# Four message-passing layers with attention: sums divided bank by bank, two folds' ends moved, the bias of v added by TensorE and v copied out by ScalarE

## The chip, the cores and the metric

The kernel runs on one core of a Trainium2 chip. The time is that of one execution on the device, in microseconds (us). A core has TensorE (PE), VectorE (DVE), ScalarE (ACT), GpSimd (POOL) and the queue engine SyncE (SP). Each works through its own list of instructions in order, and they wait for each other with semaphores.

## The reference

There are 8 graphs of 1024 nodes with 128 features. Each graph goes through four layers; each one is `x = x + layer(relu(layernorm(x)))`:

```
L0: for each node the maximum over its first 25 neighbours' rows, then relu([h, agg] @ W + b)
L1: h = x @ W; e = relu(f_src + f_dst); softmax over the neighbours; elu(att @ h)
L2: the same with a leaky relu (0.2) and no elu
L3: 8 heads of width 16: q, k, v = x @ W.T + b; softmax(q k / 4) over the neighbours; (w @ v) @ Wo.T + bo
```

The neighbours are those of a dense 1024x1024 integer adjacency matrix per graph. The biases of L0 and L3 are not zero.

## The kernel before, in words

The kernel writes out every engine's list by hand. The five programs follow the same order: `first(0, 1)`, then `both(g, par, g + 1, g + 2)` for the graphs 0 to 7, of which graphs 1 to 4 are the body of a hardware loop. In `both` the layers L1 to L3 of graph g are computed. Beside them, in gaps, stands work for two other graphs: `beside(what, ...)` does a piece of L0 of graph a = g + 1, and `ahead(what, ...)` makes the neighbour lists of graph n = g + 2. In graph 6 there is no n, in graph 7 neither a nor n. `late` is 1 in graph 0 alone, whose neighbour's L0 is one tile further back.

A tile is 128 nodes (T = 8 tiles). L0 of tile t is this chain. POOL gathers 25 rows per node (`gather`). DVE takes their maximum (`fold_rows(g, t, part)`, parts 0, 1 and 2, which `reduce_rows` calls in turn; the last instruction of part 2 frees the gathered rows). PE transposes the result (`agg_T`), ACT copies it (`evac_agg`), PE multiplies (`agg_out`), and DVE adds it to x (`finish_rows`, L737), which raises the count `abank_dve` by one. All of this goes through one PSUM bank, ABANK. So `agg_T(a, t)` waits until `abank_dve` has reached `of(a, t)`, that is until `finish_rows` of the tiles before it is done. `Count.of(g, n)` is g times the steps per graph plus n.

The attention layers L1 and L2 (`l` = 0 and 1 in the code) run like this. Normalised rows are transposed (`trans_x`, L1735). `add_rows` (L1745) makes the target terms. `add_max` on DVE takes eight masked maxima (L800) and then seven small steps that end in c (L819). PE transposes c (`c_rows`, L1778), DVE copies it (`add_row`, L824), and then per tile PE adds mask and c into PSUM, DVE adds and takes the maximum (L836), ACT takes the exponential, and PE weighs (L1796). The eight tiles of sums lie in three PSUM banks (`ADD_TILES` = tiles 0 to 2, 3 to 5, 6 and 7). `add_out` divides them (L849 reciprocals, L857 or L871 multiplies) and gives the next x, whose layernorm follows on DVE.

L3 begins with `qkv`: PE makes q, k (L1853, L1855) and v (L1858). ACT and DVE split q and k in three bf16 parts (L1305, L1311, L881, L887). DMAs stack the parts, 9 by SP and 3 by ACT for head 0, then `first_scores` (L1875) and `head_max` (L915) begin. DVE adds the bias to v on the way out of PSUM (L900).

PE fills waits with `keep_going(bank, n, c0)`: n matmuls (L1719) whose result nobody reads. What matters below is what stands in PE's list:

```
                keep_going(3, 36)
                trans_x(g, 1)
                add_rows(g, 1)
                add_proj(g, 1)
                add_sources(g, 1)
                add_colsum(g)
                if not late:
                    beside(agg_T, 2)
                add_attend(g, 1, lambda jt: listed(1, jt))
                ...
                qkv(g)
                beside(agg_T, 4 - late)
                keep_going(OUTB, 26)
                first_scores(g, lambda: beside(empties, g))
```

`add_attend(g, 1)` begins with the masks of tiles 0 and 1, `empty_sums(0)`, then `listed(1, -1)`, then `keep_going(ABANK, 24, 2 * P)`, and only then `c_rows`. `listed(1, -1)` is `agg_out(a, 2)`; in graph 0 it is a wait for `abank_dve.of(a, 2)` instead.

Of the kernel before, what the change touches and what calls it, by code (L numbers as in the profile page):

```python
# [58 lines left out]
CH_C = 1 + 6  # L59
LN_STEPS = 4 + 3 * NEWTON + 1  # L60
# [28 lines left out]
def not_first(g):  # L89

    return not isinstance(g, int) or g > 0
# [18 lines left out]
def build(nc, x, adj, W0, b0, W1, a1, W2, a2, Wq, bq, Wk, bk, Wv, bv, Wo, bo, out):  # L110
    ctx = ExitStack()
    with ctx:
# [22 lines left out]
        bcol = sb("bcol", [P, 2])  # L135
        bcol3 = sb("bcol3", [P, 2, 4], BF16)
        brow3 = sb("brow3", [3, 2, C], BF16)
# [6 lines left out]
        bvb = sb("bvb", [P, C])  # L144
# [180 lines left out]
        ch_y = count("ch_y", 3 + 1)  # L325
# [46 lines left out]
        def _(sp):  # L372
            row = lambda v: v.rearrange("(a n) -> a n", a=1)
# [8 lines left out]
                (bvb[:, :], row(bv).broadcast_to([P, C])), (bcol[:, 1:2], col(bo)),  # L382
# [130 lines left out]
        def _(dve):  # L513
# [29 lines left out]
            def prepare_weights():  # L543
# [13 lines left out]
                V.tensor_copy(brow3[:, :, :], bankb(3)[0:3, 0:2 * C].rearrange("p (t n) -> p t n", t=2)).then_inc(bias_rows, 1)  # L557
# [282 lines left out]
            def add_out(g, l):  # L840

                ch = Chain(ch_y, g, 3 * l)
                pvs = []
                for n, (t0, t1) in enumerate(ADD_TILES):
                    dve.wait_ge(pv_full.sem, pv_full.of(g, l * len(ADD_TILES) + n + 1))
                    m = t1 - t0
                    pv = ps[:, OUTB + n, 0:m * AW].rearrange("p (t c) -> p t c", t=m)
                    pvs.append((t0, t1, pv))
# [3 lines left out]
                if l == 0:  # L852
                    dve.wait_ge(x_taken.sem, x_taken.of(g, 1))
                    if not_first(g):
                        dve.wait_ge(o_stored.sem, o_stored.before(g, 16))
                    for t0, t1, pv in pvs:
                        last = V.tensor_tensor(  # L857
                            y[:, t0 * C:t1 * C].rearrange("p (t c) -> p t c", c=C), pv[:, :, 0:C],
                            rden[:, t0:t1].rearrange("p (t a) -> p t a", a=1).broadcast_to([P, t1 - t0, C]), ALU.mult)
                    last.then_inc(ch.sem, 1)  # L860
                    dve.wait_ge(ch.sem, ch.next())
                    V.scalar_tensor_tensor(out=xB[:, :, :], in0=y.rearrange("p (t c) -> p t c", t=T), scalar=0.0,
                                           in1=xB[:, :, :], op0=ALU.max, op1=ALU.add).then_inc(ch.sem, 1)
                    dve.wait_ge(ch.sem, ch.next())
                    dve.wait_ge(ye_ready.sem, ye_ready.of(g, 1))
                    V.scalar_tensor_tensor(out=xB[:, :, :], in0=ye.rearrange("p (t c) -> p t c", t=T), scalar=1.0,
                                           in1=xB[:, :, :], op0=ALU.min, op1=ALU.add).then_inc(x_ready.sem, 1)
                else:
                    for t0, t1, pv in pvs:
                        for t in range(t0, t1):  # L870
                            last = V.scalar_tensor_tensor(out=xB[:, t, :], in0=pv[:, t - t0, 0:C],  # L871
                                                          scalar=rden[:, t:t + 1], in1=xB[:, t, :],
                                                          op0=ALU.mult, op1=ALU.add)
                    last.then_inc(x_ready.sem, 1)

            def qkv(g):
# [21 lines left out]
                dve.wait_ge(v_full.sem, v_full.of(g, 1))  # L898
                for n in range(2):
                    last = V.tensor_tensor(vaug[:, 4 * n:4 * n + 4, :, 0:D],  # L900
                                           ps[:, MXB + n, :].rearrange("p (t h d) -> p t h d", t=4, h=H),
                                           bvb[:, :].rearrange("p (a h d) -> p a h d", a=1, h=H).broadcast_to([P, 4, H, D]), ALU.add)
                last.then_inc(v_ready.sem, 1)
# [61 lines left out]
            def stages(g, par, a, n):  # L965
# [195 lines left out]
        def _(act):  # L1161
# [135 lines left out]
            def add_elu(g):  # L1297
                act.wait_ge(ch_y.sem, ch_y.of(g, 2))
                A.activation(ye, y, ACT.Exp).then_inc(ye_ready.sem, 1)

            def qk_evac(g):
# [21 lines left out]
                for part in range(1, 3):  # L1323
# [36 lines left out]
            def stages(g, par, a, n):  # L1360
# [59 lines left out]
                qk_evac(g)  # L1420
                beside(load_mask, 0)
# [132 lines left out]
        def _(pe):  # L1554
# [44 lines left out]
            for n in range(2):  # L1599
# [250 lines left out]
            def qkv(g):  # L1850
# [317 lines left out]
```

## Time and profile before

| | |
|---|---|
| median of 3 runs | 2523.57 us (2522.46 to 2524.78) |
| profiled execution, its own time | 2527.21 us |
| its span (first to last instruction) | 2525.0 us |
| mean granted TensorE clock | 0.966 |
| busy: PE, DVE, ACT, POOL | 89%, 80%, 50%, 59% |

A timeline row reads: start, duration, engine, line, operation, output <- input, shapes, how many instructions were merged, and in brackets the idle time of that engine before it with what ended it. PE means matmuls (and transposes), whose ends are modelled. PEclk is the granted TensorE clock as a share of 2.4 GHz, so 0.50 is 1.2 GHz. Graph g's L1 to L3 take some 286 us each; graph 3 begins at about 1120 us.

### The profile page before, as it was taken

The numbers are of one execution on the slowest core, as the hardware profiler recorded it, in microseconds if no ns is written. First come the engines' busy times: TensorE is split into PE (matmuls) and PEld (weight loads), VectorE is DVE, ScalarE is ACT, GpSimd is POOL, SyncE is SP. The second block draws the span as 40 slices with busy tenths as digits, with TensorE's granted clock in tenths as the row PEclk, the third lists the DMA queues.
The fourth block names the chain that finished last, engine by engine and source line by source line (L and its number), as shares of the span: only waits on it lengthen the run. The fifth ranks groups of instructions, "written<-read, shape, count | busy, mean of one in ns | idle before, by whom it ended". The sixth has DMA issues, their size and how long they took to land. (4 is left out here: it accounts for less than half of the span.)

```text
span 2525.0 us, 44434 instructions
## 1 busy us (share of the span) xinstructions
PE 2245.4 (89%) x13612; PEld 1103.2 (44%) x13628; DVE 2012.8 (80%) x6212; ACT 1265.2 (50%) x1619; POOL 1497.9 (59%) x1509
## 2 busy tenths in 40 slices
PE   5896989978898898989899998989999998989898
PEld 2444643255432662336432563336532563346422
DVE  7889798786888888888888888888888778735763
ACT  5434336743367543673357533673357533572255
POOL 4775767777775777757675766757675777000000
PEclk9997999988999999999999999999999999999999
DMA  6762457545854567345764567445763458110100
GB/s 143 116 100 70 75 102 90 101 96 65 109 91 115 75 81 114 88 97 74 104 95 114 77 74 110 88 97 74 111 97 88 57 52 116 13 52 1 35 17 9
DMA packets 119034, 207.24 MB, mean 82 GB/s; under 512 B 40195, under 2 KB 65925, under 8 KB 118789
## 3 DMA queue, kind: packets, MB, share of 16 engines
q0 software_dynamic: 48000, 98.40, 36.3%
q1 hardware_dynamic: 60804, 71.56, 9.4%
q10 hardware_dynamic: 9984, 34.35, 4.3%
q8 instruction: 113, 1.85, 0.3%
q14 instruction: 133, 1.08, 0.1%
HBM read 170.20 MB, written 8.39 MB: 71 GB/s over the span
## 5 line engine op out<-in xcount | busy, mean ns | idle before, releaser
L500 POOL DMA_INDIRECT rows<-hscr,idx x1500 | 1496.6, 998 | 649.9 <-issue 527.4
L1350 ACT ACTIVATE U<-ps 128x1024 f32<-128x1024 f32 x512 | 521.7, 1024 | 349.0 <-PE ps L1918 326.9
L923 DVE CUSTOM_DVE_ANT_0 junk<-ps,mb 128x512 bf16<-128x512 f32 x768 | 510.8, 691 | 129.9 <-PE ps L1892 123.1
L1916 PE MATMUL ps<-U 99*128 99x512 bf16 x1024 | 391.0, 382 | 10.3 <-ACT U L1336 7.1
L1918 PE MATMUL ps<-mT,identbig 128*128 128x512 fp8e4 x1024 | 389.5, 380 | 0.0
L1892 PE MATMUL ps<-U 96*128 96x512 bf16 x768 | 293.7, 382 | 21.5 <-DVE mxp L923 9.8
L1929 PE MATMUL ps<-U,vaug 128*17 128x512 f32 x2048 | 269.6, 598 | 37.7 <-ACT U L1350 37.0
L1796 PEld LDWEIGHTS ps<-haug,U 128*128 128x128 f32 x2048 | 268.1, 204 | 3.4
L1796 PE MATMUL ps<-haug,U 128*128 128x131 f32 x2048 | 268.9, 289 | 0.0
L1719 PE MATMUL ps<-identb,onesb 128*128 128x512 bf16 (+1 forms) x1176 | 264.2, 364 | 0.0
L836 DVE SCALAR_TENSOR_TENSOR U<-U,dcs,ps 128x1024 f32<-128x1024 f32 x128 | 163.2, 1276 | 94.3 <-PE ps L1838 84.1
L1892 PEld LDWEIGHTS ps<-U 96*128 96x128 bf16 x768 | 74.1, 96 | 289.4 <-DVE mxp L923 231.5
L1916 PEld LDWEIGHTS ps<-U 99*128 99x128 bf16 x1024 | 100.1, 98 | 189.3 <-issue 82.2
L800 DVE CUSTOM_DVE_ANT_0 parts<-ps,mb 128x1024 bf16<-128x1024 f32 x128 | 149.0, 1221 | 26.1 <-PE ps L1745 12.5
L915 DVE CUSTOM_DVE_ANT_0 U<-ps,mb 128x1024 bf16<-128x1024 f32 x128 | 147.8, 1219 | 19.9 <-PE ps L1875 19.8
L1719 PEld LDWEIGHTS ps<-identb,onesb 128*128 128x128 bf16 x1176 | 112.0, 98 | 113.0 <-issue 1.2
L1294 ACT ACTIVATE U<-U,dcs 128x1024 f32<-128x1024 f32 x64 | 73.5, 1148 | 155.6 <-DVE U L836 155.5
L1918 PEld LDWEIGHTS ps<-mT,identbig 128*128 128x128 bf16 x1024 | 100.7, 98 | 88.4 <-issue 0.5
L1635 PE MATMUL ps<-U,parts 128*128 128x512 bf16 (+1 forms) x656 | 135.8, 360 | 1.2 <-issue 0.4
L1294 ACT ACTIVATE U<-U 128x1024 f32<-128x1024 f32 x64 | 67.6, 1056 | 121.6 <-DVE U L836 121.6
L1875 PE MATMUL ps<-U 96*128 96x512 bf16 x256 | 78.5, 389 | 44.8 <-DVE mxp L915 33.3
L1336 ACT ACTIVATE U<-ps 3x1024 bf16<-3x1024 bf16 x64 | 64.7, 1012 | 103.8 <-PE ps L1901 102.4
(226 smaller groups left out, 3064.7 us busy)
## 6 DMA issues: line engine op xcount, KB each, us to landing
adjk<-in_adj SPq DMA_DIRECT2D x64, 512.0 KB, 3.9
adjm<-in_adj ACTq DMA_DIRECT2D x64, 512.0 KB
rows<-hscr,idx POOLq DMA_INDIRECT x1500
U<-parts SPq DMA_DIRECT2D x744, 32.0 KB
x<-in_x SPq DMA_DIRECT2D x8, 512.0 KB
hscr<-hA SPq DMA_DIRECT2D x8, 512.0 KB
out_x<-U SPq DMA_DIRECT2D x8, 512.0 KB
U<-ones SPq DMA_DIRECT2D x64, 6.0 KB
```

What stands on the lines that cost most here:

```text
L500: pool.indirect_dma_start(out=rows[:, t % 2, k * C:(k + 1) * C], out_offset=None, in_=hscr[par][:, :], in_offset=bass.IndirectOffsetOnAxis ...
L800: V.tensor_tensor_reduce(out=junk_add[:, t % 2, :], in0=banks(MXB), in1=mb[:, t, :], scale=1.0, scalar=-HUGE, op0=ALU.add, op1=ALU.max, ac ...
L836: V.scalar_tensor_tensor(out=Z[:, jt % 2, :], in0=NS, scalar=dcs[:, 0, jt:jt + 1], in1=banks(zbank(l, jt)), op0=ALU.max, op1=ALU.add).then ...
L915: V.tensor_tensor_reduce(out=junk_first[:, v % 2, :], in0=banks(2 * (v % 2)), in1=mb[:, t, :], scale=1.0, scalar=-HUGE, op0=ALU.add, op1=A ...
L923: V.tensor_tensor_reduce(out=junk[:, n * HALF:(n + 1) * HALF], in0=ps[:, MXB + n, :], in1=mb[:, t, n * HALF:(n + 1) * HALF], scale=1.0, sc ...
L1350: A.activation(PT3[:, n % 2, 2 * m:2 * m + 2, :], ps[:, 2 * m:2 * m + 2, :], ACT.Exp).then_inc(p_ready.sem, 1)
L1719: M(ps[:, bank, c0:HALF], onesb[:, :], rhs, start=True, stop=True)
L1796: last = M(o, PT[:, jt, t * P:(t + 1) * P], haug[:, jt, :], start=(l == 0 and jt == 0 and t == t0), stop=(jt == T - 1 and t == t1 - 1))
L1892: M(ps[:, MXB + n, :], stackq[0:KQ, h, t * P:(t + 1) * P], stackk[0:KQ, h, n * HALF:(n + 1) * HALF], start=True, stop=True).then_inc(mx_fu ...
L1916: M(o, stackk[0:KS, h, k * P:(k + 1) * P], stackq[0:KS, h, ih * HALF:(ih + 1) * HALF], start=True, stop=False)
L1918: last = M(o, identbig[:, :], mT[:, k, ih * HALF:(ih + 1) * HALF], start=False, stop=True)
L1929: last = M(ps[32 * c:32 * c + VW, OUTB, :], vaug[:, k, grp * GH + c // 2, :], PT3[:, n % 2, c, :], start=(k == 0), stop=(k == T - 1), tile ...
```

## The change

Six edits; nothing else differs.

1. `add_out` divides each of the three banks as soon as it is full: reciprocal, semaphore, multiply, for one bank after the other, in place of three reciprocals, one semaphore and then all multiplies. The two waits of l = 0 stand first.
2. In the second attention layer DVE does only parts 0 and 1 of tile 3's fold ahead of `add_max(g, 1)`; part 2 and `finish_rows(a, 1)` come after it. In graph 0 only `finish_rows` moves.
3. Likewise part 2 of the next fold and `finish_rows(a, 3 - late)` come behind `qkv(g)`.
4. DVE's two additions of v's bias go.
5. PE adds that bias: two matmuls of 3 rows by 512 columns start the two banks of v, and the eight products accumulate. The bias row is made in the set-up from a column load, in place of a broadcast load.
6. ACT copies v out (`v_evac`), after its three transfers of the stack and ahead of the mask loads.

PE's list changes only inside `qkv` and in the set-up: `agg_T` and `keep_going` stand where they stood.

```diff
@@ add_out
-                ch = Chain(ch_y, g, 3 * l)
-                pvs = []
+                ch = Chain(ch_y, g, CH_Y * l)
+                if l == 0:
+                    dve.wait_ge(x_taken.sem, x_taken.of(g, 1))
+                    if not_first(g):
+                        dve.wait_ge(o_stored.sem, o_stored.before(g, 16))
                 for n, (t0, t1) in enumerate(ADD_TILES):
                     dve.wait_ge(pv_full.sem, pv_full.of(g, l * len(ADD_TILES) + n + 1))
...
-                    last = V.reciprocal(rden[:, t0:t1], pv[:, :, AW - 1])
-                last.then_inc(ch.sem, 1)
-                dve.wait_ge(ch.sem, ch.next())
+                    V.reciprocal(rden[:, t0:t1], pv[:, :, AW - 1]).then_inc(ch.sem, 1)
+                    dve.wait_ge(ch.sem, ch.next())
+                    if l == 0:
                         last = V.tensor_tensor(
...
+                    else:
+                        for t in range(t0, t1):
+                            last = V.scalar_tensor_tensor(out=xB[:, t, :], in0=pv[:, t - t0, 0:C],
...
@@ DVE stages
                 if not late:
-                    beside(reduce_rows, 3)
+                    beside(fold_rows, 3, 0)
+                    beside(fold_rows, 3, 1)
+                add_max(g, 1)
+                if not late:
+                    beside(fold_rows, 3, 2)
                 beside(finish_rows, 1, 1 - par)
-                add_max(g, 1)
                 add_row(g, 1)
...
-                beside(reduce_rows, 4 - late)
+                beside(fold_rows, 4 - late, 0)
+                beside(fold_rows, 4 - late, 1)
+                qkv(g)
+                beside(fold_rows, 4 - late, 2)
                 beside(finish_rows, 3 - late, 1 - par)
-                qkv(g)
@@ ACT
+            def v_evac(g):
+
+                act.wait_ge(v_full.sem, v_full.of(g, 1))
+                for n in range(2):
+                    last = A.activation(vaug[:, 4 * n:4 * n + 4, :, 0:D],
+                                        ps[:, MXB + n, :].rearrange("p (t h d) -> p t h d", t=4, h=H), ACT.Copy)
+                last.then_inc(v_ready.sem, 1)
...
                 qk_evac(g)
+                v_evac(g)
                 beside(load_mask, 0)
@@ PE qkv
+                for n in range(2):
+                    M(ps[:, MXB + n, :], ones3[:, 0:P], brow3[:, 2:3, :].broadcast_to([3, 4, C]), start=True, stop=False)
                 for t in range(T):
                     last = M(ps[:, MXB + t // 4, (t % 4) * P:(t % 4 + 1) * P], hT[:, t * P:(t + 1) * P], wT[:, 2, :],
-                             start=True, stop=True)
+                             start=False, stop=(t % 4 == 3))
```

## Rows read from the trace of the kernel before

**Rows 1.** The page, busy time, share of the span and instructions of each engine.

```profile
PE 2245.4 (89%) x13612; PEld 1103.2 (44%) x13628; DVE 2012.8 (80%) x6212; ACT 1265.2 (50%) x1619; POOL 1497.9 (59%) x1509
```

**Rows 2.** The waits: us in total, times, longest us.

```profile
ACT erow L1201 <- PE ps L1697: 85.2, 8, 12.8
...
PE ps L1778 <- DVE c L819: 25.3, 15, 5.2
...
PE ps L1735 <- DVE outT L778: 21.6, 16, 2.9
```

**Rows 3.** The timeline of DVE in graph 3, first `add_out`.

```profile
1159.88 0.17 DVE L849 RECIPROCAL rden<-ps 128x3 f32<-128x3 f32 x1
...
1161.17 1.35 DVE L857 TENSOR_TENSOR U<-ps,rden 128x384 f32<-128x384 f32 x3
```

**Rows 4.** The same, second `add_out`.

```profile
1215.69 0.17 DVE L849 RECIPROCAL rden<-ps 128x3 f32<-128x3 f32 x1
...
1216.98 2.16 DVE L871 SCALAR_TENSOR_TENSOR xB<-ps,rden,xB 128x128 f32<-128x128 f32 x8
```

**Rows 5.** DVE, graph 3, from the fold's part 2 to c.

```profile
1174.40 0.43 DVE L721 TENSOR_TENSOR rows<-rows 128x256 f32<-128x256 f32 x1
...
1175.36 1.22 DVE L800 CUSTOM_DVE_ANT_0 parts<-ps,mb 128x1024 bf16<-128x1024 f32 x1
...
1186.46 0.18 DVE L819 TENSOR_TENSOR c<-csc,c 128x8 bf16<-128x8 f32 x1
```

**Rows 6.** PE, graph 3, the same stretch.

```profile
1172.57 1.98 PE L1745 MATMUL ps<-outT,wdst 128*128 128x512 f32 x4
...
1179.88 0.33 PE L1683 MATMUL ps<-ident,agg 128*128 128x128 f32 x1
...
1182.67 2.79 PE L1719 MATMUL ps<-identb,onesb 128*128 128x256 bf16 x24
1186.69 0.61 PE L1778 MATMUL ps<-identb,c 128*3 128x128 bf16 x8 [1.23 <-DVE c L819]
```

**Rows 7.** PE, graph 0, the same place.

```profile
297.32 2.79 PE L1719 MATMUL ps<-identb,onesb 128*128 128x256 bf16 x24
301.65 0.61 PE L1778 MATMUL ps<-identb,c 128*3 128x128 bf16 x8 [1.54 <-DVE c L819]
```

**Rows 8.** Stretches (us, PE busy, granted clock, DMA) and PE rows after long idles.

```profile
611.22 1.02 PE L1778 MATMUL ps<-identb,c 128*3 128x128 bf16 x8 [5.21 <-DVE c L819]
...
621.00:623.00 2.00, 2.00 (x18) 0.70 0.83 37
...
519.54 1.03 PE L1955 MATMUL ps<-brow,ones 3*128 3x512 bf16 x2 [7.32 <-DVE U L953]
...
525.00:527.00 2.00, 2.00 (x13) 0.60 0.26 37
```

**Rows 9.** PE, graph 3, from v to the first scores.

```profile
1230.24 1.95 PE L1858 MATMUL ps<-wT,outT 128*128 128x128 f32 x16
...
1232.13 5.78 PE L1719 MATMUL ps<-identb,onesb 128*128 128x512 bf16 x26
1237.75 0.60 PE L1875 MATMUL ps<-U 96*128 96x512 bf16 x2
```

**Rows 10.** DVE, graph 3, the same stretch.

```profile
1229.49 2.06 DVE L881 SCALAR_TENSOR_TENSOR U<-ps,bqk,parts 128x512 f32<-128x512 f32 x3
...
1232.72 1.89 DVE L887 TENSOR_TENSOR parts<-U,parts 128x512 bf16<-128x512 f32 x3
1234.53 1.28 DVE L900 TENSOR_TENSOR vaug<-ps,bvb 128x512 f32<-128x512 f32 x2
```

**Rows 11.** PE after shorter idles: first scores of graph 4, and a transpose.

```profile
570.78 0.87 PE L1561 MATMUL ps<-identb,adjb 128*128 128x128 bf16 x8 [2.93 <-DVE key L627]
...
1526.40 0.76 PE L1875 MATMUL ps<-U 96*128 96x512 bf16 x2 [2.09 <-DMA U<-parts]
```

**Rows 12.** Groups by line: count, busy us, mean ns, idle before.

```profile
L713 DVE TENSOR_TENSOR rows<-rows 128x1536 f32<-128x1536 f32 x60 | 105.1, 1751 | 8.3 <-DMA rows<-hscr,idx 8.3
...
L1341 ACT ACTIVATE outT<-ps 128x512 f32<-128x512 f32 x32 | 19.0, 593 | 9.4 <-PE ps L1929 9.4
```

More of the change, by code:

```diff
@@ L59 @@
 CH_C = 1 + 6
+CH_Y = len(ADD_TILES) + 2
 LN_STEPS = 4 + 3 * NEWTON + 1
@@ L134, in build @@
         w0 = sb("w0", [P, 2, C])
-        bcol = sb("bcol", [P, 2])
-        bcol3 = sb("bcol3", [P, 2, 4], BF16)
-        brow3 = sb("brow3", [3, 2, C], BF16)
+        bcol = sb("bcol", [P, 3])
+        bcol3 = sb("bcol3", [P, 3, 4], BF16)
+        brow3 = sb("brow3", [3, 3, C], BF16)
         wadd = [sb("wadd1", [P, C + 2]), sb("wadd2", [P, C + 2])]
@@ L324, in build @@
         pv_full = count("pv_full", 2 * len(ADD_TILES))
-        ch_y = count("ch_y", 3 + 1)
+        ch_y = count("ch_y", CH_Y + len(ADD_TILES))
         ye_ready = count("ye_ready", 1)
@@ L372, in _ @@
         def _(sp):
-            row = lambda v: v.rearrange("(a n) -> a n", a=1)
             col = lambda v: v.rearrange("(n a) -> n a", a=1)
@@ L381, in _ @@
                 (bqk[:, 0:1], col(bq)), (bqk[:, 1:2], col(bk)),
-                (bvb[:, :], row(bv).broadcast_to([P, C])), (bcol[:, 1:2], col(bo)),
+                (bcol[:, 2:3], col(bv)), (bcol[:, 1:2], col(bo)),
             ]
@@ L556, in prepare_weights @@
                 V.tensor_scalar(wT[:, 0, :], ps[:, 0, 0:C], 0.25, None, ALU.mult)
[L557 removed]
+                V.tensor_copy(brow3[:, :, :], bankb(3)[0:3, 0:3 * C].rearrange("p (t n) -> p t n", t=3)).then_inc(bias_rows, 1)
                 V.tensor_copy(wtmp[:, :, :], ps[:, 1, 0:2 * P].rearrange("p (t n) -> p t n", t=2)).then_inc(s_setdve, 1)
@@ L847, in add_out @@
                     pv = ps[:, OUTB + n, 0:m * AW].rearrange("p (t c) -> p t c", t=m)
-                    pvs.append((t0, t1, pv))
-                    last = V.reciprocal(rden[:, t0:t1], pv[:, :, AW - 1])
-                last.then_inc(ch.sem, 1)
-                dve.wait_ge(ch.sem, ch.next())
[L852 to L856, printed above, removed]
+                    V.reciprocal(rden[:, t0:t1], pv[:, :, AW - 1]).then_inc(ch.sem, 1)
+                    dve.wait_ge(ch.sem, ch.next())
+                    if l == 0:
                         last = V.tensor_tensor(
                             y[:, t0 * C:t1 * C].rearrange("p (t c) -> p t c", c=C), pv[:, :, 0:C],
-                            rden[:, t0:t1].rearrange("p (t a) -> p t a", a=1).broadcast_to([P, t1 - t0, C]), ALU.mult)
+                            rden[:, t0:t1].rearrange("p (t a) -> p t a", a=1).broadcast_to([P, m, C]), ALU.mult)
+                    else:
+                        for t in range(t0, t1):
+                            last = V.scalar_tensor_tensor(out=xB[:, t, :], in0=pv[:, t - t0, 0:C],
+                                                          scalar=rden[:, t:t + 1], in1=xB[:, t, :],
+                                                          op0=ALU.mult, op1=ALU.add)
+                if l == 0:
                     last.then_inc(ch.sem, 1)
@@ L868, in add_out @@
                 else:
[L869 to L873, printed above, removed]
                     last.then_inc(x_ready.sem, 1)
@@ L897, in qkv @@
                 low(1, 1, 8)
[L898 to L903, printed above, removed]
             def head_max(g, grp, middle):
@@ L1297, in add_elu @@
             def add_elu(g):
-                act.wait_ge(ch_y.sem, ch_y.of(g, 2))
+                act.wait_ge(ch_y.sem, ch_y.of(g, CH_Y - 1))
                 A.activation(ye, y, ACT.Exp).then_inc(ye_ready.sem, 1)
@@ L1598, in _ @@
                 pe.transpose(ps[:, 0, n * P:(n + 1) * P], wnat[:, n, :], ident[:, :])
-            for n in range(2):
+            for n in range(3):
                 pe.transpose(bankb(3)[0:3, n * P:(n + 1) * P], bcol3[:, n, 0:3], identb[:, :])
```

1 line of the change is left out of this document (removed).

## The prediction

> **What bounds the kernel now.** I read the page's busy shares, then the list of waits, then the timelines of one graph of the steady loop (graph 3, some 286 us long) for VectorE (DVE) and TensorE (PE). PE is busy 89% of the span [rows 1], but much of that is filler: matmuls written by `keep_going` that compute nothing. The real limit of the stages touched here is one serial chain that goes to and fro between DVE, ScalarE and PE. The waits show it: PE waits for DVE's c before `c_rows` 15 times, and for DVE's normalised rows before the transposes 16 times [rows 2]. At both kinds of place a filler block ends just before the wait does. So the reader should look at two things: which DVE instruction a PE wait names, and what stands in PE's own queue behind that wait.
>
> **Dividing bank by bank** (`add_out`, twice per graph, 16 in all). Before, three reciprocals run first, then all the multiplies. In the first layer the first reciprocal starts at 1159.88 and the multiplies run 1161.17 to 1162.52 [rows 3]; 1.29 us pass before the first multiply, mostly waiting for PE's second and third bank. After, each bank is multiplied while PE fills the next. The same work end to end is 3 reciprocals of some 0.21 with their semaphore and 1.35 + 0.1 of multiplies, 2.1 us from 1159.88, so about 1162.0: 0.5 us earlier. In the second layer the first reciprocal starts at 1215.69 and the eight multiply-adds end at 1219.14 [rows 4]. With 3 x 0.21 + 2.16 + 0.1 of seams they end at 1218.6: 0.55 us earlier. PE idles 1.03 to 1.1 us behind each before the next transposes (the 21.6 us in 16 waits of [rows 2] less the last graph's), so nothing else becomes late. Sum: 8 x 0.5 + 8 x 0.55 = 8.4 us gained. Bounds: nothing (if the three extra waits eat it), and 16 x 0.95 = 15 us if the multiplies of two banks were fully hidden.
>
> **First moved fold** (`add_max` of the second layer now ahead of the fold's end and of `finish_rows(a,1)`). DVE's own gain: the moved part is 1174.40 to 1175.36 [rows 5], 0.96 us, but `add_max` can't start before PE's L1745 ends at 1174.55 [rows 6], so it starts at about 1174.7, 0.67 earlier, and c is ready at 1186.64 - 0.67 = 1185.97.
> The price is in PE's queue, which the diff leaves alone. In graphs 1 to 6, `agg_T(a, 2)` stands ahead of `add_attend(g, 1)`, and it waits for `abank_dve.of(a, 2)`: exactly the count that `finish_rows(a, 1)` gives. Before, that had been given at 1175.4, and L1683 ran at 1179.88 without a wait [rows 6]. Now it comes 1.04 us (0.96 plus a seam) after c: at 1187.0. Behind it in PE's order stand the mask matmuls, the empty sums, `agg_out(a, 2)`, 24 fillers of 256 columns, and only then `c_rows`. From L1683's start to the fillers' end that is 1179.88 to 1182.67 + 2.79 = 1185.46, so 5.6 us [rows 6], which before lay wholly beside `add_max`. Now all of it follows c. PE is idle from 1179.95 to 1187.1 and then works 5.6 us at the full clock: `c_rows` at 1192.7 in place of 1186.69, 6.0 us late.
> The idle of 7.1 us also costs clock. After idles of 5.21 us (611.22) and 7.32 us (519.54) PE came back at a granted clock of 0.50, i.e. 1.2 GHz, and returned to 2.4 GHz only after 11 and some 7 us [rows 8]. All 5.6 us at half rate would be 11.2; with a return after 7 us of it, 7 + (5.6 - 3.5) = 9.1. I take 10.0, between the two. That puts `c_rows` at 1197.1, 10.4 late. The clock would then be back for the bias and weighing matmuls, whereas the stretch behind `c_rows` of graph 1 (entered at half clock) is 1.1 us longer than that of graph 3; I give back 1.0. So +9.4 us in each of 6 graphs, 56 us. Bounds: 6.0 and 11.5 each.
> The Trainium skill ("TensorE: Matmul & The Clock Gate", Terms) prices a throttled stretch at its length times one minus the clock ratio. By that the low stretches of 7 and 11 us add 3.5 and 5.5 us to the 5.6, an estimate of 9.1 to 11.1; the sum would be 51 to 63 us in place of 56.
> Graph 0 has no such `agg_T`, but its PE list waits for the same count ahead of the 24 fillers (`jt == -1 and late`). Before, fillers ran 297.32 to 300.11 and `c_rows` at 301.65 [rows 7]. Now the fillers start at about 302.0 after 4.6 us idle, hence at half clock: 5.6 us, `c_rows` at 307.6, 6 us late (3.1 at full clock). Graph 7 has no neighbour and loses nothing. First place: 62 us.
>
> **Second moved fold** (`qkv` ahead of the fold's end and `finish_rows`; graphs 0 to 6). The DVE chain starts at 1228.6 in place of 1229.49, but ScalarE's copies pace it, and the last low part ends at about 1234.15 in place of 1234.61 [rows 10]. PE's queue again: `agg_T(a, 4)` stands behind the v matmuls and ahead of 26 fillers and the first scores, and waits for the moved `finish_rows(a, 3)`, now at 1234.15 + 1.04 = 1235.2. The fillers are 1232.13 to 1237.75, 5.62 us [rows 9]; they now run 1235.4 to 1241.0 at full clock. That is 10.8 us after the v matmuls' start (1230.24). Before, the first scores started 7.5 us after it in graph 3 and up to 10.4 in others where they waited for the stack's DMA (1526.40 is 9.8 after its 1516.64) [rows 11]; over the seven graphs, read off the same view, the mean is 9.0. So +1.8 at full clock. The idle is 2.7 us (1232.05 + 0.5 of bias to 1235.3). An idle of 2.93 us was followed by half clock (L1561's eight at 0.87 in place of 0.61), one of 2.09 by scores at 0.76 in place of 0.60 [rows 11]; so I add 1.7 for fillers at half clock in part: +3.5 x 7 = 24.5 us. Bounds 1.8 and 5 each. DVE is no cover: it can start the maxima at about 1238, and the scores come at 1242 or later.
>
> **Bias of v.** PE gets two matmuls of 3x512, 0.27 us apart at full clock by the pitch of their like, 0.5 us, which matters only where the fillers' end starts the scores (graph 7: +0.5; in the others it lies in the idle above). DVE loses two adds, 1.28 us [rows 10], from a stretch that ends waiting for scores. ScalarE gains two copies of 128x512, some 0.6 us each by the like copies of L1341 [rows 12], behind its three transfers; it waits there for PE before the empties row, 85.2 us in 8 waits [rows 2], so they cost 0. If that cover failed, mask loads and `evac_agg` would be 1.2 us later, still ahead of their users. One broadcast load becomes a column load in the set-up: 0.
>
> **Sum.** -8.4 + 62 + 24.5 + 0.5 = +78.6 us on the profiled execution's own 2527.2 us (span 2525.0 and 2.2 around it). The median of the runs is 3.6 us below that, so 2523.6 + 78.6 = 2602.
>
> **The rivals.**
> A. The same waits, but the clock stays up (the empty stretches end before it falls, or it recovers at once): 6 x 6.0 + 3.1 + 7 x 1.8 + 0.5 - 8.4 = +44, 2567. For it: graph 3's own gaps of 1 us keep it at 1.00. Against it: every idle over 3.7 us in PE's rows came back at half clock.
> B. PE's fillers all run at half clock in both places: 6 x 11.5 + 7 + 7 x 5 + 0.5 - 8 = +103, 2627. It needs recovery of 11 us each time, as at 611.
> C. Faster. The mechanism is DVE's chain alone: if the count that `agg_T` waits for is already given by an earlier `finish_rows`, PE never stops, the 5.6 us stay beside `add_max`, and what is left is 8.4 + 6 x 0.67 + some 2 us of earlier transfers, -14: 2509. It decides at whether L1683 still starts right behind the column sums. Against it: the count's definition (graph times 8 plus t) and that agg_T 2 needs exactly two. The Trainium skill ("PSUM — Partial Sum Buffer", Engine vs sequencer instructions) says that matmuls start in program order, which excludes that the fillers pass the waiting transpose; the trace has PE's rows in the order of the code.
> D. The change bites less, because later stages wait for something that the delay doesn't move (GpSimd's gathers, the stack's transfers), and half of the loss is absorbed: about +30, 2554. Against it: DVE waited for gathered rows 8.3 us in all [rows 12], and none of it in graph 3.
>
> **How the numbers follow.** Forecast (2580 to 2618) 0.68; B 0.08; A 0.15; D 0.05; C 0.04, of which 0.01 falls near no change. The 80% range takes in A's centre and the lower half of B: 2560 to 2622. Anything within 0.2% (5 us) of before can't be told from no change. Faster 0.03, same 0.01, slower 0.96.
>
> **What would show it.** PE's L1683 third in each graph should carry a wait of about 7 us for DVE's L737; 24 fillers should stand between c's last DVE row and L1778, at a granted clock near 0.5; DVE should idle some 10 us before L824 in place of 0.7; the fifth L1683 should wait some 2.7 us. PE's idle should rise by some 60 us and the mean clock fall below 0.966. If L1683 has no wait there, the forecast is wrong at its root; if it has and the time is near 2567, only the clock term is.

## The result, and the profile after

The changed kernel takes 2581.68 us (median of five runs, 2577.0 to 2588.61), the kernel before 2524.78 in the runs beside it. The ratio is 1.0228, with an interval of 1.0208 to 1.0248. That is 57 us slower. The forecast was 2602 (+78.6), its range 2560 to 2622. The direction, the place and the mechanism came as forecast. Four terms of the sum were mis-sized: three of them made the forecast too slow, and the fourth, too small, took part of that back.

The profiled execution spans 2575.2 us, 50.2 more than before, at a mean TensorE clock of 0.961 (before 0.966). In the changed file `agg_T` is L1688, `c_rows` L1783, the fillers L1724, `add_rows` L1750, `finish_rows` L736, the copy of c L823, the first scores L1882, their maxima L906, and the copying of v L1332. In the kernels of the experiments the same lines stand a few numbers higher or lower.

The page of the changed kernel, busy time and two groups (busy, mean ns, idle before and its releaser):

```profile
PE 2256.3 (88%) x13645; PEld 1101.8 (43%) x13645; DVE 2002.5 (78%) x6196; ACT 1272.9 (49%) x1635; POOL 1485.4 (58%) x1509
...
L1724 PE MATMUL ps<-identb,onesb 128*128 128x512 bf16 (+1 forms) x1176 | 279.9, 383 | 4.4 <-DVE xA L736 4.4
...
L906 DVE CUSTOM_DVE_ANT_0 U<-ps,mb 128x1024 bf16<-128x1024 f32 x128 | 147.8, 1220 | 40.9 <-PE ps L1882 40.9
```

PE's busy time is up by 11 us [rows 1] though hardly any work was added: 33 records more. A matmul at half clock counts as busy for longer: the 24 fillers of graph 3 took 2.79 us before [rows 6] and take 4.88 in the rows below. The 4.4 us ahead of fillers is graph 0, where the wait stands right ahead of them.

The list of waits of the changed kernel (us in total, times, longest us):

```profile
DVE c3row L823 <- PE ps L1783: 72.8, 10, 10.9
...
PE ps L1688 <- DVE xA L736: 63.6, 13, 12.4
...
PE ps L1783 <- DVE c L818: 10.4, 8, 3.6
```

A new line stands here: PE waits 13 times for `finish_rows`, six times for the third `agg_T` of a graph and seven times for the fifth (in graph 0 that is the fourth). The wait of `c_rows` for c, 25.3 us in 15 times before [rows 2], falls to 10.4 in 8: in the second attention layer of graphs 0 to 6 `c_rows` is late by its own queue and no longer waits for c at all. DVE in turn now waits for `c_rows`.

Where the 50.2 us lie, as differences of start times in the two traces, summed over the eight graphs (the v products are the eight that make v; before them the changed kernel has the two bias matmuls):

| stretch | before | after | difference |
|---|---|---|---|
| second `add_rows` to second `c_rows` | 116.1 | 182.3 | +66.2 |
| `c_rows` to the v products | 346.3 | 328.1 | -18.2 |
| v products to first scores | 70.4 | 81.2 | +10.7 |
| the last two together | 416.7 | 409.3 | -7.4 |
| all the rest of the span | 1992.2 | 1983.6 | -8.6 |

Graph 3 shows the first place. PE's timeline in the changed kernel:

```profile
1208.84 0.47 PE L1688 MATMUL ps<-ident,agg 128*128 128x128 f32 x1 [6.95 <-DVE xA L736]
1209.11 1.92 PE L1793 MATMUL ps<-mT,identbig 128*128 128x512 fp8e4 x4
...
1213.93 4.88 PE L1724 MATMUL ps<-identb,onesb 128*128 128x256 bf16 x24
1218.73 0.61 PE L1783 MATMUL ps<-identb,c 128*3 128x128 bf16 x8
```

DVE's timeline in the same stretch:

```profile
1207.65 0.18 DVE L818 TENSOR_TENSOR c<-csc,c 128x8 bf16<-128x8 f32 x1
1207.75 0.43 DVE L720 TENSOR_TENSOR rows<-rows 128x256 f32<-128x256 f32 x1
...
1208.50 0.28 DVE L736 SCALAR_TENSOR_TENSOR xA<-ps,x 128x128 f32<-128x128 f32 x1
1219.38 0.68 DVE L823 COPY c3row<-ps 3x1024 bf16<-3x1024 bf16 x1 [10.59 <-PE ps L1783]
```

c is finished at 1207.83. `finish_rows` ends 0.95 us later, and only then PE's third `agg_T` starts, after 6.95 us of idle. Behind it stand the masks, the sums and 24 fillers: 9.9 us until `c_rows`, where the same list took 5.6 at full clock [rows 6]. That is 10.9 us between c and its own transposes, where it was 0.05 [rows 5, 6]. The clock is in the windows of PE (window, its length, busy, granted clock, DMA share, GB/s), first after, then before:

```profile
1196.00:1204.00 8.00, 5.89 (x38) 1.00 0.31 49
1204.00:1209.00 5.00, 0.16 (x1) 0.56 0.70 39
1209.00:1219.00 10.00, 10.00 (x45) 0.54 0.92 40
1219.00:1226.00 7.00, 6.98 (x53) 1.00 0.37 97
```

```profile
1180.00:1187.00 7.00, 5.77 (x46) 1.00 0.70 45
1187.00:1190.00 3.00, 2.98 (x18) 0.80 0.99 44
1190.00:1196.00 6.00, 6.00 (x25) 0.53 0.85 37
1196.00:1204.00 8.00, 8.00 (x63) 1.00 0.52 145
```

After, TensorE stands at 1.2 GHz through nearly all of the idle and the fillers and is at 2.4 GHz when `c_rows` comes. Before, it was at full clock for c and half for some 7 us behind it, in the stretch that PE limits. So a part of the loss ahead of `c_rows` is given back behind it. The Trainium skill ("TensorE: Matmul & The Clock Gate", Terms) prices a throttled stretch at its length times one minus the clock ratio; here 10 us at 0.54 make an estimate of 4.6, and the list took 4.3 more than at full clock, so the trace agrees.

The second place, PE in graph 3 of the changed kernel:

```profile
1259.29 0.60 PE L1863 MATMUL ps<-brow,ones 3*128 3x512 bf16 x2
1259.82 2.05 PE L1865 MATMUL ps<-wT,outT 128*128 128x128 f32 x16
1264.08 0.33 PE L1688 MATMUL ps<-ident,agg 128*128 128x128 f32 x1 [2.21 <-DVE xA L736]
1264.24 5.78 PE L1724 MATMUL ps<-identb,onesb 128*128 128x512 bf16 x26
1269.85 0.60 PE L1882 MATMUL ps<-U 96*128 96x512 bf16 x2
```

and DVE there:

```profile
1263.74 0.28 DVE L736 SCALAR_TENSOR_TENSOR xA<-ps,x 128x128 f32<-128x128 f32 x1
...
1270.60 1.23 DVE L906 CUSTOM_DVE_ANT_0 U<-ps,mb 128x1024 bf16<-128x1024 f32 x1 [3.62 <-PE ps L1882]
```

The fifth `agg_T` waits 2.21 us, and the 26 fillers behind it take the same 5.78 us as before [rows 9]: the clock stayed up. From the v products to the first scores it is 10.03 us here and was 7.51 [rows 9]. Graphs 1 to 5 are alike. In graphs 0 and 6, after the same wait, the clock fell; graph 0:

```profile
350.31 0.30 PE L1688 MATMUL ps<-ident,agg 128*128 128x128 f32 x1 [2.21 <-DVE xA L736]
350.44 7.46 PE L1724 MATMUL ps<-identb,onesb 128*128 128x512 bf16 x26
```

The granted clock over these fillers is 0.76, and they take 1.7 us more. So in five of seven graphs the second place costs queueing alone, and in two of them queueing and clock.

### The profile page after: what moved, and what is told of

Read it like the earlier page. It is cut to its first block and busy times, and to the rows that moved or that the text cites. A ratio compares the mean times of both kernels' runs of the same rounds, so it can differ in the third digit from the quotient of the medians.

```text
span 2575.2 us, 44468 instructions
## 1 busy us (share of the span) xinstructions
PE 2256.3 (88%) x13645; PEld 1101.8 (43%) x13645; DVE 2002.5 (78%) x6196; ACT 1272.9 (49%) x1635; POOL 1485.4 (58%) x1509
## 5 line engine op out<-in xcount | busy, mean ns | idle before, releaser
L1899 PE MATMUL ps<-U 96*128 96x512 bf16 x768 | 293.0, 382 | 22.1 <-DVE mxp L914 10.5
L1724 PE MATMUL ps<-identb,onesb 128*128 128x512 bf16 (+1 forms) x1176 | 279.9, 383 | 4.4 <-DVE xA L736 4.4
L1801 PE MATMUL ps<-haug,U 128*128 128x131 f32 x2048 | 260.3, 283 | 0.0
L1801 PEld LDWEIGHTS ps<-haug,U 128*128 128x128 f32 x2048 | 257.3, 198 | 3.7
L906 DVE CUSTOM_DVE_ANT_0 U<-ps,mb 128x1024 bf16<-128x1024 f32 x128 | 147.8, 1220 | 40.9 <-PE ps L1882 40.9
L1724 PEld LDWEIGHTS ps<-identb,onesb 128*128 128x128 bf16 x1176 | 119.8, 105 | 126.6 <-DVE xA L736 4.6
L712 DVE TENSOR_TENSOR rows<-rows 128x1536 f32<-128x1536 f32 x60 | 105.1, 1752 | 9.8 <-DMA rows<-hscr,idx 9.8
```

The lines of the kernel that those rows point to most:

```text
L906: V.tensor_tensor_reduce(out=junk_first[:, v % 2, :], in0=banks(2 * (v % 2)), in1=mb[:, t, :], scale=1.0, scalar=-HUGE, op0=ALU.add, op1=A ...
L1724: M(ps[:, bank, c0:HALF], onesb[:, :], rhs, start=True, stop=True)
L1801: last = M(o, PT[:, jt, t * P:(t + 1) * P], haug[:, jt, :], start=(l == 0 and jt == 0 and t == t0), stop=(jt == T - 1 and t == t1 - 1))
L1899: M(ps[:, MXB + n, :], stackq[0:KQ, h, t * P:(t + 1) * P], stackk[0:KQ, h, n * HALF:(n + 1) * HALF], start=True, stop=True).then_inc(mx_fu ...
```

## The experiments

Each was timed beside the kernel before. Three medians of before belong to them: 2521.74 for the folds put back and for PE's list, 2527.38 for the filled wait, the division alone, v without its bias and 34 fillers, and 2524.46 for the small copies, the one copy of v and 44 fillers. So ratios are what should be compared, and a ratio times some 2525 us gives the us below. "c to first scores" and the like are start times out of the profiled execution, summed over the graphs.

**Which of the two moved folds costs what.** The first fold put back in DVE's list, all else as changed:

```diff
                 if not late:
-                    beside(fold_rows, 3, 0)
-                    beside(fold_rows, 3, 1)
-                add_max(g, 1)
-                if not late:
-                    beside(fold_rows, 3, 2)
+                    beside(reduce_rows, 3)
                 beside(finish_rows, 1, 1 - par)
+                add_max(g, 1)
```

> The changed kernel with only the first move undone: tile 3's fold and finish_rows(a,1) again ahead of add_max(g,1). Theory Q (TensorE's queue: the third agg_T waits for the moved finish_rows, and the fillers behind it follow c): in the changed trace the stretch from the second layer's add_rows to c_rows grew by 66.2 us over the graphs and the stretch behind it shrank by some 12 us more than bank-by-bank division explains, so undoing it gives 54 us back: 2582 - 54 = 2528. Rival V (the loss comes from the bias matmuls, the copies of v or the extra semaphores of the division): less than 15 us come back, 2567 or more.

Measured: 2535.75 us, ratio 1.0058 (1.0040 to 1.0076). `add_rows` to `c_rows` is back at +1.8 us against before; from v to the first scores it is +12.3. Theory Q had 54 us coming back; against the changed kernel it is 43 (1.0228 - 1.0058). It is far from rival V's 15 all the same.

The second fold put back:

```diff
-                beside(fold_rows, 4 - late, 0)
-                beside(fold_rows, 4 - late, 1)
-                qkv(g)
-                beside(fold_rows, 4 - late, 2)
+                beside(reduce_rows, 4 - late)
                 beside(finish_rows, 3 - late, 1 - par)
+                qkv(g)
```

> The changed kernel with only the second move undone: the next fold's end and finish_rows(a,3) again ahead of qkv(g). Theory Q: from v's products to the first scores the changed trace needs 10.7 us more over eight graphs, at an unchanged clock; undoing it gives that back: 2571. Rival of my prediction (3.5 us per graph with a part of the fillers at half clock): 2557. Rival V: nothing, 2582.

Measured: 2567.41 us, ratio 1.0192 (1.0172 to 1.0212). `add_rows` to `c_rows` keeps its +66.3, v to the first scores is 8.2 us shorter than before. Theory Q had 11 us coming back, and it is 9 (1.0228 - 1.0192). What it says of an unchanged clock holds for five of the seven graphs only, as shown above.

Both put back, which leaves the division, the bias of v by PE and the copying of v by ACT:

> Both moves undone; what stays is the division bank by bank, the bias of v by TensorE and v's copy by ScalarE. Theory Q: 16 divisions each 0.5 us shorter and little from v: 2525 - 8 - 1 = 2516. Rival V: 2530 or more.

Measured: 2519.99 us, ratio 0.9996 (0.9984 to 1.0009), no difference from before; theory Q's 2516 was some 4 us too low, and rival V's 2530 is ruled out. So the two moved folds are the whole loss. Against this kernel the first alone costs (1.0192 - 0.9996) x 2525 = 49 us and the second alone (1.0058 - 0.9996) x 2525 = 16; both together cost 58. The difference of 7 lies within the intervals, which are some 3 to 5 us either way for each of the four kernels. But the 10 us that the division was to gain are not seen here, a miss that the runs below take up.

**Is it the order in PE's list?** DVE's new order is kept, but for `finish_rows(a, 1)`, which goes one step further back, behind `add_row`. PE's list follows it: the third `agg_T` and its product go behind `c_rows`, the fifth behind the fillers, and graph 0's wait ahead of its fillers goes.

```diff
@@ DVE
                 add_max(g, 1)
                 if not late:
                     beside(fold_rows, 3, 2)
-                beside(finish_rows, 1, 1 - par)
                 add_row(g, 1)
+                beside(finish_rows, 1, 1 - par)
@@ PE, listed(1, jt)
-                    elif jt == -1 and late:
-                        pe.wait_ge(abank_dve.sem, abank_dve.of(a, 2))
-                    elif jt == -1:
+                    elif jt == 0 and not late:
+                        beside(agg_T, 2)
+                    elif jt == 1 and not late:
                         beside(agg_out, 2)
@@ PE stages
-                if not late:
-                    beside(agg_T, 2)
                 add_attend(g, 1, lambda jt: listed(1, jt))
...
-                beside(agg_T, 4 - late)
                 keep_going(OUTB, 26)
+                beside(agg_T, 4 - late)
```

> All of the change, and TensorE's list follows it: agg_T(a,2) stands behind the first bias matmuls (beside tile 0) and agg_out(a,2) beside tile 1, no wait of graph 0 ahead of the fillers, finish_rows(a,1) directly behind add_row, and agg_T(a,4) behind the 26 fillers. Theory Q: fillers lie beside add_max again; c is 0.67 us earlier in five or six graphs, the division gives 8, the second place about nothing: 2525 - 8 - 4 - 1 = 2512. If instead the moved DVE work itself costs the time, it stays above 2560.

Measured: 2525.11 us, ratio 1.0016 (1.0000 to 1.0033). The loss is gone though the folds' ends are still late, which shows that it came from the order of waits in PE's list. The 2512 of theory Q did not come: `add_rows` to `c_rows` is 4.0 us shorter than before, and v to the first scores 6.4 shorter, but `c_rows` to v is 10.1 longer. In graphs 2 to 4, DVE's first addition of the second layer to its first reciprocal, the stretch that PE limits, takes 27.97 us in place of 26.9, and `agg_T` and `agg_out` now stand in it. The move takes them out of a place where they were free.

**How much of the first place is idle and how much clock.** The changed kernel with 32 fillers of 512 columns ahead of the third `agg_T`, so that PE computes through its wait:

```diff
                 if not late:
+                    beside(keep_going_of, 3, 32)
                     beside(agg_T, 2)
```

> The changed kernel with 32 more fillers of 512 columns (6.9 us) between the column sums and the third agg_T, beside add_max, so that TensorE isn't idle while it waits for finish_rows. Theory Q with clock: from agg_T to c_rows 5.6 us in place of 9.9 in graphs 1 to 6, but the half clock may come back behind c_rows (up to 2.5 us each): 10 to 26 us below the changed kernel, 2556 to 2572. Rival (the 9.9 us are not clock but waits for ScalarE's copy): no change, 2582.

Measured: 2568.03 us, ratio 1.0163 (1.0137 to 1.0188). PE in graph 3 of this kernel, its timeline and then its windows:

```profile
1204.82 7.08 PE L1724 MATMUL ps<-identb,onesb 128*128 128x512 bf16 x32
1211.85 0.33 PE L1688 MATMUL ps<-ident,agg 128*128 128x128 f32 x1
...
1217.36 0.61 PE L1786 MATMUL ps<-identb,c 128*3 128x128 bf16 x8
...
1212.00:1217.00 5.00, 5.00 (x38) 1.00 0.93 42
...
1220.00:1226.00 6.00, 6.00 (x37) 0.73 0.74 158
```

The clock stays at 1.00, and `agg_T` to `c_rows` is 5.5 us. `add_rows` to `c_rows` is +45.3 us against before, in place of +66.2; in graphs 2 to 6 it is +5.7 to +6.2 each in place of +9.8 to +10.6. So the plain queueing that the prediction had at 6.0 is measured at 6.0, and some 4.2 us per graph are clock. Graph 1 won nothing: its `agg_T` still waits 5.96 us behind the 32 fillers, and the stretch stays 12.0 above before. Of the 21 us won in this stretch some 16 are left in the time. A part of the loss of clock stands behind `c_rows` instead (0.73 in the last window), and from `c_rows` to the v products it is 3.5 us more than in the changed kernel.

**The division alone.** The kernel before with only `add_out` changed:

> The kernel before with only the division bank by bank. In every profile with it the stretch from the first reciprocal to the layernorm is 0.6 us shorter, 16 times. Theory P (it lies on the path wholly): 9.7 us less than before, ratio 0.996. Rival S (the gain is taken by the next thing that is late: TensorE, the stack's transfers, the clock): under 3 us less, as the kernel with both folds put back showed.

Measured: 2515.02 us, ratio 0.9960 (0.9943 to 0.9978): 10 us faster. DVE in graph 3 of the changed kernel shows the form, and it is the same in every kernel that divides so:

```profile
1182.36 0.17 DVE L850 RECIPROCAL rden<-ps 128x3 f32<-128x3 f32 x1
1182.57 0.56 DVE L853 TENSOR_TENSOR U<-ps,rden 128x384 f32<-128x384 f32 x1
...
1183.92 0.42 DVE L853 TENSOR_TENSOR U<-ps,rden 128x256 f32<-128x256 f32 x1
...
1187.00 1.26 DVE L575 BATCH_NORM_STATS2 lnB<-xB 128x6 f32<-128x128 f32 x6
```

The first multiply starts 0.21 us behind the first reciprocal, where it was 1.29 [rows 3]. From the first reciprocal to the first statistics of the layernorm it takes 4.64 us, before 5.20; in the second layer 2.91, before 3.49.

**Then the change of v costs what the division gains.** Between the kernel with the division alone (0.9960) and the one with both folds back (0.9996) only v is different. First, the latter without PE's two matmuls of the bias and without any bias on v:

```diff
-                for n in range(2):
-                    M(ps[:, MXB + n, :], ones3[:, 0:P], brow3[:, 2:3, :].broadcast_to([3, 4, C]), start=True, stop=False)
                 for t in range(T):
                     last = M(ps[:, MXB + t // 4, (t % 4) * P:(t % 4 + 1) * P], hT[:, t * P:(t + 1) * P], wT[:, 2, :],
-                             start=False, stop=(t % 4 == 3))
+                             start=True, stop=True)
```

> Both folds put back, division and v's copy by ScalarE kept, and the two bias matmuls of v left out, so v's bias is missing in the output. Theory P: in the kernel with both folds back the stretch from the transposes to v's products is 0.63 us longer than before in each graph and swallows 5 of the 9.7 us; without it the time is 5 us below that kernel and some 9 to 11 below before. Rival S: as with the bias, 2 us below before.

Measured: 2520.62 us, ratio 0.9979 (0.9966 to 0.9991). `c_rows` to the first scores is 409.3 us with no bias by PE and 413.2 with it; with the division alone it is 409.8. So the bias matmuls cost 4 us in the eight graphs: they lengthen the way from the transposes to the v products from 4.85 to 5.48 us in each. The ratios agree (0.9996 and 0.9979), though their intervals overlap. Theory P's 5 us against the kernel with both folds back is near that, but its 9 to 11 below before did not come; it is 5. The rest is not in that stretch. It is mostly in one place, the end of graph 2, where the hardware loop, whose body holds two graphs, jumps back. ACT there, with the division alone:

```profile
1114.03 1.02 ACT L1256 ACTIVATE mT<-ps 128x1024 fp8e4<-128x1024 bf16 x1 [2.38 <-issue]
```

In every kernel of this study in which ACT copies v in two instructions, this idle is 4.2 to 4.7 us, and in the four with no such copies, the kernel before among them, 2.3 to 2.5. Is it the work, or the list? Two kernels ask. The division alone, v as before, and behind ACT's transfers a wait and two copies of four columns:

```diff
+            def two_small(g):
+                act.wait_ge(v_full.sem, v_full.of(g, 1))
+                for n in range(2):
+                    A.activation(spare[:, n, :], parts[:, 1, 1, 4 * n:4 * n + 4], ACT.Copy)
...
                 qk_evac(g)
+                two_small(g)
```

> The kernel with only the division bank by bank (2515 in its own run, ratio 0.996), v's bias still added by VectorE, and behind ScalarE's stack transfers a wait for v and two copies of 4 columns into a spare tile: the same number of ScalarE instructions as the copying of v, but next to none of its work. Every kernel in which ScalarE copies v out shows ScalarE idle 4.7 us ahead of an mT copy once, behind graph 2 (the loop's back edge); the others show 2.4 us there. Theory S (the size and position of ScalarE's list make that idle): the 4.7 us stand here too, graph 2's stretch from the first scores to the next c grows from 178.9 to some 183 us, time 2518 to 2520. Theory W (the work of the copies, or their time, makes it): 2.4 us as before, time within 1 us of 2515.

Measured: 2515.3 us, ratio 0.9968 (0.9951 to 0.9986). ACT's row of this kernel:

```profile
1111.18 3.11 ACT L1257 ACTIVATE mT<-ps 128x1024 fp8e4<-128x1024 bf16 x3 [4.71 <-issue]
```

And the kernel with both folds back, with v copied by one instruction in place of two:

```diff
-                for n in range(2):
-                    last = A.activation(vaug[:, 4 * n:4 * n + 4, :, 0:D],
-                                        ps[:, MXB + n, :].rearrange("p (t h d) -> p t h d", t=4, h=H), ACT.Copy)
-                last.then_inc(v_ready.sem, 1)
+                A.activation(vaug[:, 0:T, :, 0:D],
+                             ps[:, MXB:MXB + 2, :].rearrange("p n (t h d) -> p (n t) h d", t=4, h=H),
+                             ACT.Copy).then_inc(v_ready.sem, 1)
```

> Both folds' ends back in their old places, the division and v's bias by TensorE as in the change, and v copied out by ScalarE in one instruction of 1024 elements in place of two of 512. Theory S (ScalarE's list): one instruction less; the idle behind graph 2 is somewhere between 2.4 and 4.7 us, and the time 2515 to 2520. Theory W (the work): the idle stays at 4.7 and the time stays at that of two copies, ratio 0.9996, some 2520 to 2525.

Measured: 2522.08 us, ratio 0.9998 (0.9985 to 1.0011). Its row:

```profile
1116.41 1.94 ACT L1248 ACTIVATE mT<-ps 128x1024 fp8e4<-128x1024 bf16 x2 [4.08 <-issue]
```

The two small copies do next to no work, and the idle is 4.71 us: it comes from what stands in ACT's list, the wait or the copies, and not from copying v. With one instruction less it is 4.08. The stretch from graph 2's first scores to the next first `c_rows` is longer wherever the idle is, though not in the order of the idles: 178.9 us with the division alone, 184.2 with the small copies, 185.1 with one copy of v, 183.4 with two. The price in the whole time is less sure. Theory S said 2518 to 2520, and the median is 2515.3: other stretches of that kernel came out 4 to 5 us shorter, and the intervals (0.9951 to 0.9986 against 0.9943 to 0.9978) allow anything from a gain of 7 us to a loss of 11. So S holds for the idle and missed on the time; W missed on the idle, and its time, within 1 us of 2515, came. With one copy of v the idle is again as S said, between 2.4 and 4.7, and the time, 2522.08, in W's range and not in S's. That this idle costs time in the whole kernel is therefore not shown.

**Can the half clock behind `c_rows` be had back?** The division alone, with 34 and with 44 in place of 24 fillers ahead of the second `c_rows`:

```diff
-                    keep_going(ABANK, 24, 2 * P)
+                    keep_going(ABANK, 34, 2 * P)
```

> Division only, and 34 in place of 24 fillers ahead of c_rows of the second layer. They fill 1.1 of the 1.23 us in which TensorE waits for c. Theory C (the stretch at half clock behind c_rows comes from the idle time before it, and costs 1.5 to 2.5 us per graph, as it was absent in the changed kernel, where the stretch from the first logits to the division fell from 26.9 to 24.4 us): 8 to 15 us below the kernel with the division only. Rival: the half clock there comes from the waits behind c_rows, and nothing changes.

> The division bank by bank alone, and 44 in place of 24 fillers of 256 columns ahead of the second c in each graph (34 gave a ratio of 0.9947 against 0.996 for 24). Ten fillers take 1.16 us at full clock. The block started at 1182.67 with 24 in graph 3 and c was ready 5.2 us later, so 44 end (5.1 us) just about with c. Theory 1 (the half clock behind c comes from the idle ahead of it): it goes in all graphs, another 3 to 6 us less, 2505 to 2508. Theory 2 (clock falls elsewhere instead, or the fillers now delay c's transposes by up to 1 us per graph): no further gain or a loss, 2510 to 2516.

Measured: with 34 2510.43 us, ratio 0.9947 (0.9926 to 0.9967), the lowest of all kernels here; with 44 2512.94 us, ratio 0.9956 (0.9943 to 0.9969). The three counts can't be told apart from each other (24 gave 0.9960), so the 8 to 15 us expected of 34 did not come, nor the 3 to 6 of theory 1 for 44. Graph 4 with 44 fillers, PE's timeline and windows:

```profile
1463.95 4.98 PE L1718 MATMUL ps<-identb,onesb 128*128 128x256 bf16 x44
1468.85 0.61 PE L1777 MATMUL ps<-identb,c 128*3 128x128 bf16 x8
...
1464.00:1469.00 5.00, 5.00 (x48) 1.00 0.40 52
...
1472.00:1476.00 4.00, 4.00 (x21) 0.73 1.05 47
```

Here PE does not idle ahead of `c_rows`, and still the clock dips behind it. Over the graphs, `c_rows` to the first scores falls from 409.8 us (24) to 407.1 (34) and 403.1 (44), while `add_rows` to `c_rows` grows from 115.7 to 117.6 and 122.0. For 44 that is the longer block, which now ends behind c: 15.0 us in graphs 2 to 6, where it was 13.8 to 14.2. For 34 it is mostly graph 7 (14.8 in place of 13.3), and that graph comes out at 13.3 in some kernels with 24 fillers and at 14.7 in others, before among them. With 44, what is won behind c is paid ahead of it. So theory 2 of that run holds: the idle ahead of c is not the only thing that decides that dip. Over the graphs the dip is shorter (3.4 us in five graphs, none in graph 3, where with 24 fillers, as before, it was 6.8 in graphs 2 to 5); what causes the rest stays open.

## Why the prediction was right, and where its sum was off

**The root was right.** The prediction said that `agg_T` waits for a count that now comes behind c, and that everything behind it in PE's list follows. It gave the signs: a wait of about 7 us at the third `agg_T` for the fold's end (measured 6.88 to 7.44 in five graphs, 12.38 in graph 1), the fifth waiting some 2.7 us (measured 2.20 to 2.30), DVE idle some 10 us before its copy of c (10.59), the mean clock below 0.966 (0.961). One sign came smaller: PE's idle, the span less its busy time, rose by 39 us (279.6 to 318.9) and not by some 60; `c_rows` waits 15 us less for c, and PE counts 11 us more as busy. Putting DVE's order back removes the loss, and so does moving PE's list along.

**First moved fold: +62 forecast, 49 measured.** The loss ahead of `c_rows` was nearly exact: the working's 10.4 per graph and 6 for graph 0 make 68, and the trace has 67.7 in graphs 0 to 6 (66.2 with graph 7, which the change does not touch there and which came out 1.4 shorter). In graphs 2 to 6 it divides as the prediction did: 6.0 of queue and 4.2 of clock (forecast 4.4). Graph 0 has 4.66 of the 6, graph 1 11.8, as its third `agg_T` waits longest. What failed is the step "I give back 1.0". The rows with the answer were there to read: before, the stretch behind `c_rows` ran at 0.53 for some 6 us, and after the change the clock came back just ahead of it. The time from DVE's first addition to its first reciprocal fell from 26.9 (graph 1: 27.4) to 24.4 us in graphs 1 to 5, 2.5 or more each. With the first fold alone moved, `c_rows` to first scores is 393.9 us, against 413.2 with none moved: 19 us back, where I had counted 6. Of these, in this pair of traces, 13 lie ahead of the v products, nearly all of it between DVE's first addition and its first reciprocal, the stretch of the half clock. The other 6 lie between v and the first scores, which wait for the stack's DMA in four graphs with none moved and in one with the first fold moved; the forecast gave nothing back there. I had taken the give-back from a comparison of graph 1 with graph 3, and both of them ran at half clock behind c, so that pair could not show the price. Nor is its 1.1 us what the trace has: from `c_rows` to DVE's first reciprocal it is 30.8 us in graph 1 and 29.0 in graph 3, 1.8 more. This is the largest error of the sum.

**Second moved fold: +24.5 forecast, 16 measured.** The working was 1.8 of queue and 1.7 of clock, seven times. What failed is the clock term, put at 1.7 us in each graph: after the same 2.2 to 2.3 us of idle the 26 fillers take 5.77 or 5.78 us as ever in graphs 1 to 5, and 7.46 in graphs 0 and 6. Where the clock fell its price was 1.7 as forecast, but it fell in two graphs of seven (in three of seven with only the second fold moved). The length of an idle alone does not decide it in these rows; what does stays open. The queue term was right. The working counts from where the v products started before, so the bias ahead of them belongs in: from the first matmul of `qkv` to the first scores the trace has +15.0 us in graphs 0 to 6. Less the 3.4 of clock that is 1.7 per graph, where the working had 1.8.

**Division: -8.4 forecast, -10 measured.** Each of the 16 is 0.56 to 0.69 us shorter; the forecast had 0.5 to 0.55. PE's idles behind it, 1.03 to 1.1 us in the working, go up to 1.32 in graphs 0 to 6 of the kernel before, which changes nothing.

**The change of v: +0.5 forecast, about 9 measured** (0.9996 against 0.9960; the intervals leave 2 to 17). This is measured with no fold moved. The bias by PE had been counted in one graph only, since I let `agg_T`'s wait swallow it in the others. With no such wait it is 0.63 in each, some 4 us. In the changed kernel the wait is there and swallows it, as forecast: the fifth `agg_T` starts when `finish_rows` is done, 2.2 us after v products that come 0.63 later. So that step was right for the changed kernel; the 16 us of the second fold are measured against a kernel that already pays for the bias. ACT's copies were counted at nothing by looking at what they delay on the spot, and that step was wrong. With them in the list the idle at the loop's end is some 2.3 us longer, and that stretch some 4 to 6 us; whether this is the rest of the 9 is not shown, as the kernel with two small copies had the same idle and lost no time.

The sum again with the measured terms: 49 + 16 - 10 + 9 = 64, against 57 (ratio 1.0228). Each term has some 5 us of uncertainty, and the separate costs of the two folds, 65, are above the 58 that they cost together, which may be that uncertainty. The forecast's sum, 79, is 22 above the 57 measured: it has 13, 8 and 2 us too much for the two folds and the division and 8 too little for v, and the 7 between 65 and 58 come on top. That the 8 for v took part of the excess back was luck.

**The rivals.** A (the clock stays up, 2567) is refuted for the first place by the windows at 0.54 and right for the second in five graphs of seven. B (all at half clock, 2627) is refuted: even at the first place `agg_T` to `c_rows` comes out at 9.9 us rather than 11.2, and the second runs at full clock in those five. C (no stop of PE, 2509) is refuted by the wait of 6.95; that matmuls start in program order, on which its exclusion rested by the Trainium skill ("PSUM — Partial Sum Buffer", Engine vs sequencer instructions), is what the rows of PE show: the 24 fillers need nothing of the fold and still start behind the waiting transpose. D (half absorbed, 2554) is refuted in its size, but three tenths of the first loss (19 of 66) were indeed given back: some 13 us by the clock, which D did not name, and some 6 where first scores waited for the stack's transfers, which it did.

## What to carry to other kernels

When a producer's instruction is moved past another in one engine's list, find the consumer in the other engine's list and ask whether it stands ahead of the consumer of what you wanted sooner; here 0.7 us won for c made its transposes 10 us later in each graph, since `agg_T`, its followers and 24 fillers stood between. A filler block is free only as long as nothing above it waits, and what is free in one stretch is paid in full where PE is the limit, as moving `agg_T` along showed. Where a stretch ran at half clock before, price what happens to that stretch too: a loss ahead of it can be paid back in it, and a gain ahead of it can be lost in it.

## What the runs showed of the hardware that was not expected

The half-clock stretch moves rather than goes. It stood behind c before (0.53), ahead of c after the change (0.54), and partly behind c again (0.73) when the wait was filled; with 44 fillers graphs 3 and 4 both had no idle ahead of c, and graph 3 was free of it while graph 4 dipped to 0.73. Nor does one length of idle have one outcome: behind 2.2 us of it the same 26 fillers took 5.78 us in five graphs of the changed kernel and 7.46 in two.

A wait and two ScalarE copies of four columns, in a run of some 1,600 ScalarE instructions, double an idle of 2.38 us to 4.71 at the end of graph 2, where the loop's body ends. It is put down to "issue", so to nothing that the profile shows. One copy in place of two gives 4.08. Why the list's make-up does this was not tried.
